# Eight-head attention on unpadded q and k in 32-row TensorE tiles, with one load ring

## The chip, the cores and the metric

The kernel runs on the 8 cores of one Trainium2 chip, and no core talks to another: each takes 16 of the 128 graphs. The metric is the device time of the slowest core in microseconds (us). Five engines work beside each other and meet at semaphores: TensorE (PE, matmuls), VectorE (DVE), ScalarE (ACT), GpSimd (POOL) and SyncE (SP), which here only starts transfers (DMA).

## The reference, cut to what matters

Each graph has 128 nodes with 128 features and a 0/1 adjacency. Four layers follow one another, each on the layernormed, relu'd x and with a residual:

```python
h = relu(layernorm(x)); x = x + gated_graph(h, adj)          # 3 GRU steps
h = relu(layernorm(x)); x = x + additive_attention_rows(h, adj)
h = relu(layernorm(x)); x = x + additive_attention_columns(h, adj)
h = relu(layernorm(x)); x = x + transformer_block(h, adj)    # the last stage

# transformer_block, 8 heads of 16 features
allowed = (adj > 0) | (adj.T > 0) | eye
q, k, v = split(h @ Wqkv.T + bqkv)
s = where(allowed, (q / 4) @ k.T, -inf)                      # per head, 128x128
y = layernorm(h + softmax(s) @ v @ Wo.T + bo)
out = layernorm(y + relu(y @ W1.T + b1) @ W2.T + b2)
```

## The kernel before, in words

**Tiling.** A core's 16 graphs form 4 sets of 4 graphs (`SETS`, `G`). A set's features are 128 rows by 512 columns (`NB`), which is one PSUM bank; the eight banks are called A to H. The order of each engine's instructions is written out by hand in `write_engines`; nothing is reordered, and an engine that waits holds all that is written behind it.

**Loading.** SP's queue carries x of sets 0 and 1, adj of sets 0 and 1 in one transfer of 512 KB, then x and adj of sets 2 and 3, and behind them the constant copies: the zero-filled q buffer is copied seven times and the k buffer three times (`fill_others`, L207 and L210, 512 KB each). ACT's queue carries `gru_pack` (579 KB, the GRU's weights), `pack` (1030 KB) and `row_pack` (384 KB). At the start PE folds GRU weights together (`fold_gates`, L221) and turns the first features (L163); DVE makes the adjacency for PE (L452) and splits the folded weights (L234, L236).

**Projection for the last stage.** Per set, PE makes q, k (L1015, L1019) and v (L1025) and the mask of barred pairs. ACT rounds q and k to f16 (L1049) and copies that high part once more (L1055), DVE makes the low part (L1073). SP stores the three parts in DRAM scratch (L955) and fetches them back (L964), so that each head has its 16 features three times, beside each other, as rows of one stack: high, high and low for q, high, low and high for k. With two rows for a shift a head takes 50 rows, and two heads stand in one 128-row buffer. One matmul of 128 rows then gives a head's scores to the precision of three f16 products.

**Attention units.** A unit is one graph and one parity, that is four heads, with one bank of 128x512 scores. There are 8 units in a set, 32 in all (`UNITS`, `ALL_UNITS`).
- By query: a bar matmul (L1126, the barred pairs as a large negative number) and four score matmuls (L1132) fill bank A or B in turn; DVE takes each query's maximum (L1234).
- After the eighth unit of a set the maxima are turned (`turn_top`, L1158, bank B), negated and split in two f16 parts (L1243, L1245), and SP copies them into the two shift rows of q (L1116).
- By key: the same matmuls with the operands exchanged fill bank C, D or E, with the shift now inside them; ACT takes the exponential (L1212).
- `weigh` (L1182) multiplies with v, eight small matmuls of 17 columns to 128, since v is f32 with a column of ones, in four column tiles of the array; `evacuate` (L1251) copies the pair of units to SBUF, `turn_back` (L1192) turns it, `divide` (L1256, L1258) divides by the sums.

**Order.** 13 units are asked by query (`START`) before the first goes by key, and later 13 ahead of it (`AHEAD`), so that the shift is back from its way through DRAM queues in time. The first pieces of the FFN stand between the last units, from unit `HEAD` = 20 on: on PE `turn_ctx` (L1382) and `project_ctx` (L1389) for sets 0 and 1 and `turn_y(0)`; on DVE a table of pieces, `head`. Behind unit 31 come the FFN slots of the four sets (hidden layer from L1405 on, second layer, layernorms).

Of the kernel before, what the change touches and what calls it, by code (L numbers as in the profile page):

```python
# [9 lines left out]
P = 128  # L10
# [9 lines left out]
PAIRS = HEADS // 2  # L20
DFF = 4 * P
# [147 lines left out]
def weights(nc, mk, io, w, banks, q, k):  # L169
# [5 lines left out]
    ident_ready, keys_set, queries_set = sem("ident_ready"), sem("keys_set"), sem("queries_set")  # L175
    keys_in, queries_in = sem("keys_in"), sem("queries_in")
# [4 lines left out]
    def load(act):  # L181
        act.dma_start(gru_pack[:], io["gru_pack"]).then_inc(gru_in, 16)
        act.dma_start(w["pack"][:], io["pack"]).then_inc(pack_in, 16)
        act.dma_start(w["row_pack"][:], io["row_pack"].partition_broadcast(P)).then_inc(rows_in, 16)
# [14 lines left out]
    def fill_first(pool):  # L199
        pool.memset(q[0][0][:], 0.0).then_inc(queries_set, 1)  # L200
        pool.memset(k[0][:], 1.0).then_inc(keys_set, 1)

    def fill_others(sp):

        sp.wait_ge(queries_set, 1)
        for n in range(1, 2 * SETS):
            sp.dma_start(q[n // 2][n % 2][:], q[0][0][:]).then_inc(queries_in, 16)  # L207
        sp.wait_ge(keys_set, 1)
        for m in range(1, SETS):
            sp.dma_start(k[m][:], k[0][:]).then_inc(keys_in, 16)  # L210
# [60 lines left out]
    parts.gate_biases, parts.wake, parts.load, parts.constants, parts.fill_first = gate_biases, wake, load, constants, fill_first  # L271
    parts.fold_gates, parts.fold_scores, parts.gate_weights = fold_gates, fold_scores, gate_weights
    parts.folded_gates, parts.score_weights, parts.other_weights = folded_gates, score_weights, other_weights
    parts.hidden_weights, parts.ident_ready, parts.fill_others = hidden_weights, ident_ready, fill_others
    parts.keys_in, parts.queries_in = keys_in, queries_in
# [6 lines left out]
def gated_graph(nc, mk, io, w, x_sb, adj, norm, wt, banks):  # L282
# [13 lines left out]
    x_in, adj_in = mk.per_set("x_in"), [sem("adj_in0"), sem("adj_in1")]  # L296
# [152 lines left out]
    def vector(dve):  # L449
        def adjacency(m):  # L450
            dve.wait_ge(adj_in[m // STREAMS], 16)
            nc.vector.tensor_scalar(columns_of(A, m), columns_of(adj, m), 0, None, ALU.not_equal).then_inc(A_ready, 1)  # L452
# [32 lines left out]
        def run():  # L485
            moments(nc, dve, norm, GRU, x_of(GRU))
# [84 lines left out]
def additive_attention(nc, mk, w, x_sb, adj, barred, norm, hT, hT_ready, gru, banks):  # L571
# [335 lines left out]
    def gpsimd(pool):  # L907
        def mask(m):
            pool.wait_ge(gru.adj_in[m // STREAMS], 16)
            nc.gpsimd.tensor_scalar(columns_of(barred, m), columns_of(adj, m), 0, MASKED, ALU.is_le,  # L910
                                    ALU.mult).then_inc(barred_ready, 1)
# [17 lines left out]
def project(nc, mk, w, norm, links, hT, hT_ready, wt, att, scr, q, k, v, h, barred, banks):  # L929
# [6 lines left out]
    RING = 3  # L936
    qk16 = [[mk.sb(f"{n}{i}", [P, 3, NB], F16) for i in range(RING)] for n in ("q16", "k16")]
    LOW, HIGH2 = (1, 2), (2, 1)
# [896 lines left out]
```

## Time and profile before

| | us |
|---|---|
| median of 3 runs (lowest to highest) | 264.92 (264.63 to 266.27) |
| the profiled execution, slowest core | 263.2 |
| its span on core 5, first to last instruction | 261.4 |
| the other cores' spans | 255.6 to 260.5 |
| PE / DVE / ACT / POOL busy on core 5 | 83% / 78% / 52% / 34% |
| first exponential / last exponential of the attention | 173.28 / 215.77 |
| first matmul of the FFN's hidden layer | 217.04 |

The profile is of one execution on its slowest core, core 5; its times count from the span's first instruction. "Granted clock" is the share of TensorE's full speed (2.4 GHz) that the throttle gave in a stretch: 1.00 is the upper level, 0.50 the lower one (1.2 GHz).

### The profile page before, as it was taken

The page shows a single profiled execution, that of the slowest core. Times are in us where ns is not written, and L with a number is a line of the kernel's source. Part 1 is how long each engine was busy: PE and PEld are TensorE (multiplying, and loading weights), DVE is VectorE, ACT ScalarE, POOL GpSimd, SP SyncE. Part 2 cuts the span into 40 slices and gives each one's busy share as a digit, 9 for nine tenths or more (in the row PEclk, how much of TensorE's full clock was granted, in tenths as well). Part 3 has the DMA queues.
Part 4 walks back from the last instruction along what each step waited for, and adds up shares of the span by engine and source line. Part 5 has one row for each costly group of instructions (what it writes and reads, how often), then busy time and mean ns, then how long its engine had stood idle before and what let it go on. Part 6 is the DMA issues. An engine that isn't in the chain of part 4 may idle for free.

```text
span 261.4 us, 4690 instructions; the slowest of 8 cores (255.6 to 261.4 us)
## 1 busy us (share of the span) xinstructions
PE 216.5 (83%) x1652; PEld 135.9 (52%) x1652; DVE 204.2 (78%) x599; ACT 135.0 (52%) x292; POOL 87.8 (34%) x89
## 2 busy tenths in 40 slices
PE   5489898889998867778789966699999999977780
PEld 1144544445443555657676543366666666773670
DVE  0577999998989795687999956387776487999983
ACT  1026655566565673888879951253435555422230
POOL 8110434332275841113111397000000053472641
PEclk9658999999999998999999999799999999997996
DMA  5989910000000000000000498863000000000111
GB/s 124 281 175 418 393 48 0 3 0 1 3 1 0 0 3 0 0 3 3 1 0 3 142 240 208 139 186 60 3 3 3 4 3 3 0 3 38 43 41 41
DMA packets 8216, 17.09 MB, mean 65 GB/s; under 512 B 1280, under 2 KB 4608, under 8 KB 8064
## 3 DMA queue, kind: packets, MB, share of 16 engines
q1 hardware_dynamic: 7760, 14.75, 20.1%
q10 hardware_dynamic: 432, 2.04, 2.9%
q8 instruction: 13, 0.21, 0.4%
q14 instruction: 11, 0.09, 0.1%
HBM read 7.28 MB, written 4.19 MB: 44 GB/s over the span
## 4 chain that ended last, share of the span: by engine, by line
PE 31%; DVE 30%; DMA 12%; issue 11%; ACT 9%; SPq 2%; POOL 2%; DVEq 1%; POOLq 0%; ACTq 0%
DMA adj<-in_adj 6%; DMA k_scratch<-proj_k 4%; DVE ffn_xo L1542 4%; DVE norm_z L153 3%; ACT att_probs L733 3%; DVE gru_rn L504 3%; DVE gru_state L534 3%; DVE gru_split L462 2%; PE bankH L1192 2%; DVE gru_kept L529 2%; PE bankF L1182 2%; DMA k<-k_scratch 2%; PE bankG L1182 2%; SPq L964 2%; DVE gru_split L460 1%
## 5 line engine op out<-in xcount | busy, mean ns | idle before, releaser
L142 POOL TENSOR_TENSOR norm_rstd<-norm_vareps,minus_half 128x4 f32<-128x4 f32 x16 | 16.3, 1018 | 52.6 <-DVE norm_vareps L128 52.6
L142 POOL TENSOR_TENSOR ffn_norm_rstd<-ffn_norm_vareps,minus_half 128x4 f32<-128x4 f32 x4 | 4.1, 1032 | 53.5 <-DVE ffn_norm_vareps L128 53.5
L118 DVE BATCH_NORM_STATS2 norm_stats<-x_sb 128x6 f32<-128x128 f32 x64 | 13.9, 280 | 9.4 <-DMA x_sb<-in_x 9.1
L551 POOL TENSOR_TENSOR gru_zh<-gru_z,gru_state 128x512 f32<-128x512 f32 x8 | 10.2, 1270 | 21.3 <-ACT gru_z L433 21.3
L1234 DVE TENSOR_REDUCE attn_top<-bankA 128x4 f32<-128x512 f32 x16 | 11.0, 685 | 8.0 <-PE bankA L1132 7.6
L1234 DVE TENSOR_REDUCE attn_top<-bankB 128x4 f32<-128x512 f32 x16 | 11.0, 686 | 5.0 <-PE bankB L1132 4.9
L153 DVE TENSOR_SCALAR norm_z<-x_sb,norm_mv,norm_rstd 128x128 f32<-128x128 f32 x48 | 14.2, 359 | 0.8 <-POOL norm_rstd L142 0.7
L551 POOL TENSOR_TENSOR gru_zh<-gru_z,gru_first 128x512 f32<-128x512 f32 x4 | 5.1, 1268 | 22.9 <-ACT gru_z L433 22.9
L1542 DVE SCALAR_TENSOR_TENSOR ffn_xo<-ffn_centred,ffn_rstd,ffn_lifted 128x128 f32<-128x128 f32 x16 | 11.6, 776 | 1.2 <-DVE ffn_centred L1529 1.2
L1126 PE MATMUL bankA<-barred,minus_ident 128*128 128x512 bf16 x16 | 6.3, 396 | 5.9 <-DMA k<-k_scratch 5.1
L440 ACT ACTIVATE gru_n<-gru_arg,b_in 128x512 f32<-128x512 f32 x12 | 8.7, 722 | 3.1 <-DVE gru_arg L508 3.0
L1212 ACT ACTIVATE attn_probs<-bankE 128x512 f32<-128x512 f32 x10 | 6.0, 597 | 8.3 <-PE bankE L1132 8.3
L1459 ACT ACTIVATE ffn_hidden<-bankC,pack 128x512 f32<-128x512 f32 x4 | 2.7, 687 | 14.3 <-PE bankC L1410 14.3
L1212 ACT ACTIVATE attn_probs<-bankD 128x512 f32<-128x512 f32 x11 | 6.6, 597 | 6.9 <-PE bankD L1132 6.9
L1212 ACT ACTIVATE attn_probs<-bankC 128x512 f32<-128x512 f32 x11 | 6.6, 597 | 6.3 <-PE bankC L1132 6.3
L1435 PE MATMUL bankG<-pack,ffn_hidden 128*128 128x128 f32 x80 | 9.8, 275 | 0.0
L1435 PEld LDWEIGHTS bankG<-pack,ffn_hidden 128*128 128x128 f32 x80 | 9.6, 192 | 0.2
L430 ACT ACTIVATE gru_r<-bankD,b_rz 128x512 f32<-128x512 f32 x6 | 4.1, 688 | 10.6 <-PE bankD L344 10.6
L529 DVE TENSOR_TENSOR gru_kept<-gru_keep,gru_n 128x512 f32<-128x512 f32 x12 | 8.2, 687 | 1.5 <-ACT gru_n L440 1.2
L1353 POOL TENSOR_TENSOR ffn_rstd<-ffn_vareps,minus_half 128x4 f32<-128x4 f32 (+1 forms) x5 | 4.5, 907 | 14.1 <-DVE ffn_vareps L1523 14.1
L430 ACT ACTIVATE gru_r<-bankC,b_rz 128x512 f32<-128x512 f32 x6 | 4.1, 688 | 9.2 <-PE bankC L344 9.2
L534 DVE TENSOR_TENSOR gru_state<-gru_kept,gru_zh 128x512 f32<-128x512 f32 x12 | 8.3, 692 | 0.1
(336 smaller groups left out, 699.2 us busy)
## 6 DMA issues: line engine op xcount, KB each, us to landing
q<-q SPq DMA_DIRECT2D x7, 512.0 KB, 17.7
k<-k SPq DMA_DIRECT2D x3, 512.0 KB, 16.3
q_scratch<-proj_q SPq DMA_DIRECT2D x4, 384.0 KB, 4.0
k_scratch<-proj_k SPq DMA_DIRECT2D x4, 384.0 KB, 4.4
q<-q_scratch SPq DMA_DIRECT2D x8, 192.0 KB, 4.6
k<-k_scratch SPq DMA_DIRECT2D x8, 192.0 KB, 4.7
pack<-in_pack ACTq DMA_DIRECT2D x1, 1030.5 KB, 12.0
x_sb<-in_x SPq DMA_DIRECT2D x4, 256.0 KB, 14.1
```

The lines of the kernel that those rows point to most:

```text
L118: nc.vector.bn_stats(norm.stats[i % 2][:, g, :], x[:, graph(g)])
L142: nc.gpsimd.tensor_tensor(norm.rstd[s][:], norm.vareps[s][:], w["minus_half"][:], ALU.pow).then_inc(norm.rstd_ready, 1)
L153: inst = nc.vector.tensor_scalar(z[:, graph(g)], x[:, graph(g)], norm.mv[s][:, g, 0:1], norm.rstd[s][:, g:g + 1], ALU.subtract, ALU.mult)
L440: nc.scalar.activation(n[s][:], arg[s][:], ACT.Tanh, bias=w["b_in"][:], scale=1 / GATE_SCALE).then_inc(n_ready, 1)
L529: nc.vector.tensor_tensor(kept[s][:], keep[s][:], n[s][:], ALU.mult).then_inc(kept_done, 1)
L534: nc.vector.tensor_tensor(state[s][:], kept[s][:], zh[s][:], ALU.add).then_inc(state_ready, 1)
L551: nc.gpsimd.tensor_tensor(zh[s][:], z[s][:], h_of(k, s)[:], ALU.mult).then_inc(zh_ready, 1)
L1182: inst = nc.tensor.matmul(o_b[go % 2][32 * j:32 * j + HD + 1, par * P:(par + 1) * P], v[:, go, 2 * j + par, :], probs[n % RING][:, graph(j ...
L1212: nc.scalar.activation(probs[n % RING][:], s2_b[n % RING][:], ACT.Exp).then_inc(probs_ready, 1)
L1234: nc.vector.reduce_max(out, s1_b[u % 2][:].rearrange("p (a n) -> p a n", a=PAIRS), AX.X).then_inc(top_ready, 1)
L1435: inst = nc.tensor.matmul(out_bank(f, g)[:, graph(g)], hidden[s][:, b, graph(g)], w["Wff2_T"][:, b, :], start=first and b == 0 and g == gr ...
L1542: inst = nc.vector.scalar_tensor_tensor(out=xo[s][:, graph(g)], in0=centred2[s][:, graph(g)], scalar=rstd2[s][:, g:g + 1], in1=lifted[s][: ...
```

## The change

q and k are no longer stacked. A unit becomes half a set (two graphs) and one pair of heads, and so four blocks of 128x128: two graphs by two parities. A pair of heads takes 32 rows of q and k as the projection left them. Since both heads of a pair stand in the same 32 rows, DVE makes two masked copies of q, one per parity, in which the other head's rows are zero (two `tensor_scalar` of 128x1024 f16 per set, in `lows`). A block's scores are three matmuls of 32 rows (high by high, high by low, low by high), so a unit has 12 instead of 4. Four units go together: two by query and two by key, in two pairs of heads each, and their matmuls alternate over the four row tiles of the array (`all_scores`).

The shift no longer goes through SP. DVE spreads the maxima of a set to 128 columns (a copy of 128x128), PE turns them, DVE casts and combines them to one f16 tile, and per keyed unit four more matmuls of 32 rows add it (`shifts`), with a constant `select` as the other operand. DRAM scratch, constant copies, the second copy of the high part on ACT and POOL's two fills (1.80 us each) go. `evacuate`, `turn_back` and `divide` work on four units at a time: 8 copies of 128x512 instead of 16 of 128x256, 8 times four transposes, 8 reciprocals with two multiplications.

PE takes two units per step. `AHEAD` is 10, and with it `HEAD` becomes 23. All loads stand in SP's queue: x0, `gru_pack`, x1, adj0, adj1, `pack`, `row_pack`, x2, x3, adj2, adj3, with a transfer per set for adj. DVE makes a few marks from the identity at the start, ACT makes `select`.

```diff
     def load(sp):
-        for half in range(TURNS):
-            sets = slice(half * STREAMS * G, (half + 1) * STREAMS * G)
-            for m in range(half * STREAMS, (half + 1) * STREAMS):
-                sp.dma_start(graphs_of(x_sb, m), graphs_of(io["x"], m)).then_inc(x_in[m], 16)
-            sp.dma_start(adj[:, sets], io["adj"][:, sets]).then_inc(adj_in[half], 16)
+        nodes_in(0)
+        wt.load_gates(sp)
+        nodes_in(1)
+        edges_in(0)
+        edges_in(1)
+        wt.load_rest(sp)
...
     def vector(dve):
         def lows(p):
...
+            for par in range(2):
+                nc.vector.tensor_scalar(q[p][par][:], q16[p % 2][:], w["head_mark"][:, par:par + 1], None,
+                                        ALU.mult).then_inc(heads_ready, 1)
...
+        def score(bank, n, j, term, by_query):
+            (m, half, pair), (g, par), (a, b) = at(n), block(j), HI_LO[term]
+            rows, nodes = slice(Q * pair, Q * (pair + 1)), graph(2 * half + g)
+            left, right = q[m][par][rows, a, nodes], k[m][rows, b, nodes]
+            if not by_query:
+                left, right = right, left
+            return nc.tensor.matmul(bank[:, graph(j)], left, right, start=False,
+                                    stop=j == 3 and term == len(HI_LO) - 1)
...
+        def all_scores(asked, keyed):
+
+            sides = [(s1_b[n % 2], n, True) for n in asked] + [(s2_b[n % RING], n, False) for n in keyed]
+            for j in range(4):
+                for term in range(len(HI_LO)):
+                    for bank, n, by_query in sides:
+                        inst = score(bank, n, j, term, by_query)
...
+        def scores(first, ahead):
+            for n in (first, first + 1):
+                await_key(n)
+                bar(s2_b[n % RING], n)
+            asked = bar_queries(ahead)
+            shifts(first)
+            all_scores(asked, (first, first + 1))
...
         def maxima(n):
...
+            if u == UNITS - 1:
+                after(dve, top_mm, m)
+                dve.wait_ge(top_ready, n + 1)
+                nc.vector.tensor_copy(spread[:], top[m][:].unsqueeze(2).broadcast_to([P, PAIRS, 4, BLOCKS_OF_PAIR])
+                                      ).then_inc(spread_ready, 1)
...
         def unit(n):
-            if 2 <= n <= SETS * UNITS and n % 2 == 0:
-                evacuate(n // 2 - 1)
-            if n >= 4 and n % 2 == 0:
-                divide(n // 2 - 2)
+            if 4 <= n <= ALL and n % 4 == 0:
+                evacuate(n // 4 - 1)
+            if n >= 6 and n % 4 == 2:
+                divide((n - 6) // 4)
...
-    FIRST, START, AHEAD = 9, 13, 13
+    AHEAD = 10
     HEAD = ALL_UNITS - AHEAD + 1
...
-            t.queries(0, 8)
             p.queries(SETS - 1)
-            t.queries(8, 9)
             p.keys(SETS - 1)
-            t.queries(9, 10)
+            t.queries(0, 2)
             p.values(SETS - 1)
-            t.queries(10, 12)
+            t.queries(2, 4)
             p.mask(SETS - 1)
-            t.queries(12, START)
+            t.queries(4, AHEAD)
             for n in range(ALL_UNITS + 1):
-                t.queries(queries_by(n), queries_by(n + 1))
-                t.unit(n)
+                if n % 2 == 0:
+                    if n < ALL_UNITS:
+                        t.scores(n, n + AHEAD)
+                    if n > 0:
+                        t.weigh(n - 2)
+                        t.weigh(n - 1)
+                    if n >= 6 and n % 4 == 2:
+                        t.turn_back((n - 6) // 4)
```

PE in the middle of the attention, before: one unit by query, one by key and one weighed follow each other.

```order
L1126 MATMUL bankA<-barred,minus_ident 128x512
L1132 MATMUL bankA<-k,q 128x128 x4
L1126 MATMUL bankE<-barred,minus_ident 128x512
L1132 MATMUL bankE<-q,k 128x128 x4
L1182 MATMUL bankF<-attn_probs,v 17x128 x4
L1126 MATMUL bankB<-barred,minus_ident 128x512
L1132 MATMUL bankB<-k,q 128x128 x4
```

PE there after: the end of one step's 48 score matmuls over four banks, the two weighed units, and the start of the next step.

```order
L1136 MATMUL bankA<-k,q 128x128
L1136 MATMUL bankB<-k,q 128x128
L1136 MATMUL bankE<-q,k 128x128
L1136 MATMUL bankC<-q,k 128x128
L1219 MATMUL bankF<-attn_probs,v 17x128 x8
L1126 MATMUL bankD<-barred,minus_ident 128x512
L1126 MATMUL bankE<-barred,minus_ident 128x512
L1126 MATMUL bankA<-barred,minus_ident 128x512
L1126 MATMUL bankB<-barred,minus_ident 128x512
L1144 MATMUL bankD<-attn_shift,select 128x128
L1144 MATMUL bankE<-attn_shift,select 128x128
```

Both banks of maxima now fill at the same time, and both are read before the next two fill.

DVE where a set's maxima are complete, before (bank B holds the turned maxima when L1243 reads it).

```order
L1234 TENSOR_REDUCE attn_top<-bankB 128x4
L1251 COPY attn_oT<-bankF 128x256
L1256 RECIPROCAL attn_inv<-bankH 128x8
L1258 TENSOR_TENSOR ctx<-bankH,attn_inv 128x2x4x16
L1243 TENSOR_SCALAR attn_shift<-bankB 32x128
L1245 SCALAR_TENSOR_TENSOR attn_shift<-bankB,attn_shift 32x128
L1234 TENSOR_REDUCE attn_top<-bankA 128x4
```

DVE there after.

```order
L1261 TENSOR_REDUCE attn_top<-bankB 128x4
L1266 COPY attn_spread<-attn_top 128x128
L1283 COPY attn_oT<-bankF 128x512
L1275 CAST attn_rounded<-bankB 128x128
L1277 SCALAR_TENSOR_TENSOR attn_shift<-attn_rounded,low_mark,bankB 128x128
L1261 TENSOR_REDUCE attn_top<-bankA 128x4
```

The copy to `spread` has come in ahead of PE's transpose, and a copy of 512 columns stands ahead of the cast.

DVE at the hand-over to the FFN, before.

```order
L153 TENSOR_SCALAR ffn_norm_z<-ffn_y,ffn_norm_mv,ffn_norm_rstd 128x128 x4
L1251 COPY attn_oT<-bankG 128x256
L1256 RECIPROCAL attn_inv<-bankH 128x8
L1258 TENSOR_TENSOR ctx<-bankH,attn_inv 128x2x4x16
L1474 TENSOR_TENSOR ffn_y<-bankB,h 128x512
L118 BN_STATS ffn_norm_stats<-ffn_y 128x6 x4
L1251 COPY attn_oT<-bankF 128x256
L1256 RECIPROCAL attn_inv<-bankH 128x8
L1258 TENSOR_TENSOR ctx<-bankH,attn_inv 128x2x4x16
L1496 CAST ffn_ysplit<-ffn_yT 128x512
L1498 TENSOR_TENSOR ffn_ysplit<-ffn_yT,ffn_ysplit 128x512
```

DVE there after.

```order
L1288 RECIPROCAL attn_inv<-bankH 128x16
L1291 TENSOR_TENSOR ctx<-bankH,attn_inv 128x128 x2
L155 TENSOR_SCALAR ffn_norm_z<-ffn_y,ffn_norm_mv,ffn_norm_rstd 128x128 x4
L1505 TENSOR_TENSOR ffn_y<-bankB,h 128x512
L1283 COPY attn_oT<-bankG 128x512
L120 BN_STATS ffn_norm_stats<-ffn_y 128x6 x4
L1527 CAST ffn_ysplit<-ffn_yT 128x512
L1529 TENSOR_TENSOR ffn_ysplit<-ffn_yT,ffn_ysplit 128x512
```

The FFN's pieces stand three units later against the attention: the first `norm_z` now stands behind the last but one division, and the last copy of weighed values (bank G) stands between it and the split of y.

## Rows read from the trace of the kernel before

**Rows 1.** Span and granted clock of two cores.

```profile
core 0: 255.7 us, clock 0.980
core 5: 261.4 us, clock 0.947
```

**Rows 2.** Windows of core 5: length, busy of each engine, clock, DMA share, GB/s.

```profile
0.00:9.00 9.00, 3.58 (x4) 1.18 (x4) 0.00 (x0) 1.28 (x1) 5.80 (x14) 0.96 0.70 152
9.00:20.00 11.00, 8.91 (x30) 4.47 (x31) 8.48 (x36) 1.92 (x4) 2.08 (x2) 0.50 0.90 235
```

**Rows 3.** Timeline of the start: start, duration, what, idle time before it and releaser.

```profile
9.39 1.62 PE L221 MATMUL bankA<-wt_gru_pack 128*128 128x384 f32 x2 [4.26 <-DMA wt_gru_pack<-in_gru_pack]
...
12.98 1.12 PE L163 MATMUL bankC<-ident,norm_z 128*128 128x128 f32 x4 [0.70 <-DVE norm_z L153]
...
17.23 0.43 DVE L452 TENSOR_SCALAR gru_A<-adj 128x512 f16<-128x512 int32 x1 [1.11 <-DMA adj<-in_adj]
```

**Rows 4.** Timeline of the projection and of the first units by query.

```profile
144.67 1.08 PE L1015 MATMUL bankF<-hT,pack 128*128 128x512 f32 x2
...
155.05 0.39 PE L1126 MATMUL bankA<-barred,minus_ident 128*128 128x512 bf16 x1 [1.08 <-DMA k<-k_scratch]
...
165.59 0.61 PE L1126 MATMUL bankA<-barred,minus_ident 128*128 128x512 bf16 x1 [4.05 <-DMA k<-k_scratch]
```

**Rows 5.** Timeline of three maxima in a row, banks A, B and A again.

```profile
155.70 0.69 DVE L1234 TENSOR_REDUCE attn_top<-bankA 128x4 f32<-128x512 f32 x1 [2.74 <-PE bankA L1132]
...
156.31 0.68 DVE L1234 TENSOR_REDUCE attn_top<-bankB 128x4 f32<-128x512 f32 x1
...
157.10 0.69 DVE L1234 TENSOR_REDUCE attn_top<-bankA 128x4 f32<-128x512 f32 x1
```

**Rows 6.** Timeline of PE in the middle of the attention.

```profile
178.65 0.44 PE L1192 MATMUL bankH<-ident,attn_oT 128*128 128x128 f32 x2
...
178.92 0.38 PE L1126 MATMUL bankA<-barred,minus_ident 128*128 128x512 bf16 x1
...
179.14 0.39 PE L1132 MATMUL bankA<-k,q 128*128 128x128 f16 x4
...
179.36 0.38 PE L1126 MATMUL bankE<-barred,minus_ident 128*128 128x512 bf16 x1
...
179.58 0.39 PE L1132 MATMUL bankE<-q,k 128*128 128x128 f16 x4
...
179.89 0.41 PE L1182 MATMUL bankF<-attn_probs,v 128*17 128x128 f32 x8
```

**Rows 7.** The eight matmuls of one `weigh` by source line: shortest, median and longest, ns.

```profile
L1182 PE MATMUL bankF<-attn_probs,v x8: 272/278/284, 179.9 to 180.0; 128*17 128x128 f32 x8
```

**Rows 8.** Timeline of ACT: the exponentials of units 0, 20 and 30.

```profile
173.28 0.60 ACT L1212 ACTIVATE attn_probs<-bankC 128x512 f32<-128x512 f32 x1 [0.63 <-PE bankC L1132]
...
201.09 0.60 ACT L1212 ACTIVATE attn_probs<-bankE 128x512 f32<-128x512 f32 x1 [0.29 <-PE bankE L1132]
...
214.52 0.60 ACT L1212 ACTIVATE attn_probs<-bankC 128x512 f32<-128x512 f32 x1
```

**Rows 9.** Timeline where the maxima of set 1 are turned.

```profile
175.88 0.28 PE L1158 MATMUL bankB<-ident,attn_top 128*32 128x128 f32 x1
...
176.29 0.27 DVE L1243 TENSOR_SCALAR attn_shift<-bankB 32x128 f16<-32x128 f32 x1
```

**Rows 10.** Timeline of the FFN's pieces and its first slot.

```profile
204.08 1.06 PE L1389 MATMUL bankA<-pack,ffn_ctxT 128*128 128x128 f32 x8
...
213.92 0.87 DVE L118 BATCH_NORM_STATS2 ffn_norm_stats<-ffn_y 128x6 f32<-128x128 f32 x4
...
217.04 0.59 PE L1405 MATMUL bankC<-ffn_ysplit,Wff 128*128 128x512 f16 x2
...
219.41 1.10 DVE L153 TENSOR_SCALAR ffn_norm_z<-ffn_y,ffn_norm_mv,ffn_norm_rstd 128x128 f32<-128x128 f32 x4
...
221.58 0.69 DVE L1474 TENSOR_TENSOR ffn_y<-bankA,h 128x512 f32<-128x512 f32 x1 [1.07 <-PE bankA L1389]
```

More of the change, by code:

```diff
@@ L164, in turn_z, with weights @@
     inst.then_inc(norm.z_turned, 1)
-def weights(nc, mk, io, w, banks, q, k):
+def weights(nc, mk, io, w, banks):
     sem = mk.sem
@@ L485, in run @@
         def run():
+            wt.marks(dve)
             moments(nc, dve, norm, GRU, x_of(GRU))
@@ L1123, in tensor, with bar @@
     def tensor(pe, proj):
-        def scores(bank, m, u, by_query):
-            g, par = u // 2, u % 2
-            nc.tensor.matmul(bank[:], w["minus_ident"][:], graphs_of(barred, m)[:, g:g + 1].broadcast_to([P, HALF, P]),
+        def bar(bank, n):
+            m, half, _ = at(n)
+            nc.tensor.matmul(bank[:].rearrange("p (g r n) -> p g r n", g=2, r=2), w["minus_ident"][:],
+                             graphs_of(barred, m)[:, 2 * half:2 * half + 2].unsqueeze(2).broadcast_to([P, 2, 2, P]),
@@ L1127, in scores @@
                              start=True, stop=False)
-            for pair in range(PAIRS):
-                left, right = q[m][par][:, pair, graph(g)], k[m][:, pair, graph(g)]
-                if not by_query:
-                    left, right = right, left
-                inst = nc.tensor.matmul(bank[:, graph(pair)], left, right, start=False, stop=pair == PAIRS - 1)
-            return inst
-        def by_query(n):
+        def score(bank, n, j, term, by_query):
[6 more added lines that the diff above has]
+                                    stop=j == 3 and term == len(HI_LO) - 1)
@@ new lines, in shifts @@
+        def shifts(first):
+            for j in range(4):
+                for n in (first, first + 1):
+                    m, half, pair = at(n)
+                    rows = slice(Q * pair, Q * (pair + 1))
+                    nc.tensor.matmul(s2_b[n % RING][:, graph(j)], w["select"][rows, 4 * half + j, :],
+                                     shift[m][rows, :], start=False, stop=False)
+        def all_scores(asked, keyed):
+            sides = [(s1_b[n % 2], n, True) for n in asked] + [(s2_b[n % RING], n, False) for n in keyed]
+            for j in range(4):
+                for term in range(len(HI_LO)):
+                    for bank, n, by_query in sides:
+                        inst = score(bank, n, j, term, by_query)
+                        if j == 3 and term == len(HI_LO) - 1:
+                            inst.then_inc(s1_mm if by_query else s2_mm, 1)
@@ L1189, in turn_back @@
                 pe.wait_ge(proj.barred_ready, SETS)
-            after(pe, ctx_ready, go)
-            for half in range(2):
-                inst = nc.tensor.transpose(turn_b[:, graph(half)], oT[go % 2][:, graph(half)], w["ident"][:])
+            after(pe, ctx_ready, 2 * go)
+            for pair in range(PAIRS):
+                inst = nc.tensor.transpose(turn_b[:, graph(pair)], oT[go % 2][:, graph(pair)], w["ident"][:])
             inst.then_inc(o_turned, 1)
-        def unit(n):
-            if n < SETS * UNITS:
-                by_key(n // UNITS, n % UNITS)
-            if 0 < n <= SETS * UNITS:
-                weigh(n - 1)
-            if n >= 4 and n % 2 == 0:
-                turn_back(n // 2 - 2)
         parts = Parts()
-        parts.queries, parts.unit = queries, unit
+        parts.queries, parts.scores, parts.weigh, parts.turn_back = queries, scores, weigh, turn_back
         return parts
```

282 lines of the change are left out of this document (130 added, 152 removed).

## The prediction, made before the changed kernel ran

> **What bounds the kernel now.** I read the cores first, since the time is the slowest one's: core 5 needs 261.4 us at a granted clock of 0.947, core 0 255.7 us at 0.980 [rows 1]. The profiled execution took 263.2 us, the median is 264.92; I work on core 5's span and add 1.7 us at the end.
>
> Then the windows of the start, which show transfers and the lower clock together: to 9 us 152 GB/s, from 9 to 20 us 235 GB/s at clock 0.50 [rows 2]. The timeline says who waits for them: PE waits 4.26 us for `gru_pack`, then 0.70 us for `norm_z`, and DVE waits 1.11 us for adj [rows 3].
>
> The constant copies and the trip through DRAM look costly, but they only matter where somebody waits. PE waits 1.08 us before the first unit and 4.05 us before the second set's first unit [rows 4]. The latter wait is early in the attention, when queries run ahead; what counts is when the exponentials come. They start at 173.28, 201.09 and 214.52 us for units 0, 20 and 30 [rows 8]: 1.39 us per unit up to unit 20, then 1.34. In that stretch PE is never idle by its timeline [rows 6]: bar 0.22, four scores 0.22, the same by key, `weigh` about 0.35, and two transposes 0.27 every other unit. So PE's row of starts bounds the attention, and DVE's maxima fit beside it.
>
> **The start: -3.5 us.** x0 and `gru_pack` are 835 KB and now first in one queue. At about 195 GB/s (152 GB/s over 9 us, of which the first 2 move nothing) they take 4.3 us and, with a microsecond for completion, land near 7.4 instead of about 9.3: -1.9. The 0.70 us for `norm_z` go, as x0 lands before the weights, and so does the 1.11 us for adj [rows 3], whose part for set 0 now is 256 KB behind 1.1 MB and lands near 10. That is 3.7; the marks on DVE give back 0.2. Bounds: 2.0, if the queue gives the rate of 0 to 9 us as it stands, and 4.5. POOL's fills go too; nobody waited for them.
>
> **To the first exponential: +0.5 us.** PE ends the masks of set 2 at about 154.0, where it then waits 1.08 us [rows 4]. It now does q and k of set 3, 1.08 and about 1.0 us, and the first two units, ready at 157.5. But DVE stands behind `lows` of set 3, whose k arrives at about 157.0 (ACT's pass of 0.6 behind PE), and the heads. The two copies with `head_mark` are new and in no row. The nearest is L452, 128x512 to f16 in 0.43 us [rows 3]; twice the columns is 0.43 to 0.86 each. I take the upper end, as POOL works then: 157.0 + 0.74 (a low part) + 1.72 = 159.5 for the first maximum, against 155.70 [rows 5]. The heads of sets 0 to 2 fall in DVE's idle 2.74 us ahead of that row.
>
> Then the alternation of the two engines. Two maxima take 1.29 us, since the second starts 0.61 after the first and lasts 0.68 [rows 5]. Bank A can be barred while B is read; B's bar (0.22) begins about 0.06 behind the second maximum. Both banks' matmuls alternate, so neither is ready until all are: a mode change 0.09 (from a unit's scores to `weigh` 0.31 us pass for 0.22 of work [rows 6]), 24 matmuls in two row tiles, and 0.2 until the next maximum. If the two tiles overlap, a pair costs the 0.055 of one 128x128 (0.22 for four [rows 6]): 0.66. One round is 1.29 + 0.06 + 0.22 + 0.09 + 0.66 + 0.2 = 2.5 us. Before, two units were asked in 1.40 (155.70 to 157.10 [rows 5]). Four such rounds, one set's turning (1.3, below) and a double step (2.9, below) are 14.3: the first exponential is at 173.8, against 173.28. The gain of the vanished 4.05-us wait and of three units less is spent on slower rounds.
>
> **Ten double steps: +5.4 us.** A step of two units by query and two by key: two maxima 1.29, 0.06, B's bar 0.22, mode 0.09, eight shift matmuls in two row tiles 0.22, twelve groups of four score matmuls, 0.2. All hangs on a group's price g. It lies between 0.056, perfect overlap, and 0.224, none. The nearest row of tiles is `weigh`, in column tiles: the eight last 0.278 each and 0.41 together [rows 6, 7], so the last starts 0.13 after the first, and a group of four costs at most 0.13, where one full f32 matmul of 128 columns takes 0.11 (L1389: eight in 1.06, the last of 0.27 [rows 10]). The ratio is 1.2; I take g = 0.065. Then twelve are 0.78 and the step 2.87. Weighing (0.6 to 0.7), two bars by key (0.44) and mode changes lie beside the maxima; with four transposes (0.44) every other step they are 0.25 longer than these, so such a step is 3.1. Mean 3.0, ten are 30.0.
>
> Two sets' turnings lie in it. Each is a chain: spread copy 0.30, transpose 0.28 and 0.06, cast 0.28, combination 0.3 (L1158 took 0.28 and L1243 started 0.41 behind it [rows 9]), 0.06 to B's bar: 1.3; the copy of 512 columns ahead of the cast (0.69, as a maximum) outlasts the transpose by 0.3: 1.6. Before, the turned maxima cost 0.4 between other work. Sum 33.2, against 27.8 (173.28 to 201.09 [rows 8]): +5.4.
>
> "TensorE: Matmul & The Clock Gate" of the Trainium skill (Packing small matmuls) measured 3.07 times for four row tiles of 512 columns. By that rule, as an estimate, g would be 0.073 and the total 1.0 us higher; no row here shows four row tiles.
>
> **Units 20 to 30: +1.9 us.** There are no queries beyond unit 31, so no lock step. First 2.9 (the last maxima and their spread stand in PE's way by `turn_top`), then four steps of PE's own work: two bars 0.44, shifts 0.22, 24 scores 0.67, two weighed 0.6, transposes 0.22: 2.15. The FFN's pieces are 0.5 and 0.9 twice (L1389 lasts 1.06 [rows 10]), 2.8; waits for the last shift 1.0. Together 15.3, against 13.43 [rows 8].
>
> **Hand-over: +6.1 us.** Before, the hidden layer's first matmul came 2.52 us after exponential 30 [rows 8, 10]. Now `norm_z` of set 0 stands behind the division of units 24 to 27. From exponential 30: two weighed and four transposes 1.25, division 0.85 (three operations of about 0.27), `norm_z` 1.10 [rows 10], PE's turn 0.4, then weighing 30 and 31 to 4.5. DVE: the copy from bank G 0.69, statistics 0.87 [rows 10], cast 0.43, low part 0.69: 7.2. That is +4.7. The second term is set 2: its sum came 4.54 after the first hidden matmul (217.04 to 221.58 [rows 10]). Now the last division comes first, so set 1's variance, POOL's root (1.0) and `norm_z` begin later, and the sum comes at 5.95: +1.4. From there the rest is unchanged.
>
> **Sum.** -3.5 + 0.5 + 5.4 + 1.9 + 6.1 = +10.4: span 271.8, execution 273.6, median 275.3. Free are the removed DMAs, ACT's copies (ACT waits before each exponential) and fewer evacuations (same columns).
>
> **Rivals.**
> 1. *Row tiles run one after another.* g is 0.224, +19.1 in the ten steps, +3 in the rounds and +3 at the end: about 300. For it only that no row shows the overlap; against it, `weigh`.
> 2. *The start of each matmul with its weight load is the limit.* At a column group's 0.13 [rows 6, 7] the ten steps cost 7.8 more: 283. At half of that excess, 279. By the same page's rule on starts (Back-to-back issue gap: never below about 25 ns), as an estimate, g would be 0.10 and the total about 279.5. Against that rule: `weigh` starts its eight within 0.13 us, 19 ns apart.
> 3. *The other side: no lock step, maxima run beside the scores.* Place: the rounds and the ten steps. If PE found its bank free each time, a round would be bound by DVE at 1.36 and a step by PE at 2.6: the first exponential at 159.5 + 8.3 = 167.8 (-5.5), then 26.0 (-1.8, turnings inside). With -3.5, +1.9 and +6.1 the sum is -2.8: 262.1. It decides where a score matmul into A starts before the maximum of B ends. The order speaks against it.
> 4. *The clock.* If every core comes to core 0's 0.980, since PE is busy earlier and doesn't wait 4.05 us, the slowest gains 5.7 [rows 1]: 269.6. With one of the hand-over's terms also gone it would be within 1% of before. For it: the clock of 0.50 from 9 to 20 us [rows 2]; against it, PE was busy 8.91 of 11 us there and still had the lower level.
> 5. *The hand-over is hidden* (weighing and copies earlier than by my chain): 269.2; together with the clock 263.5, no change.
>
> **How the numbers follow.** Forecast with its bounds (268 to 280) 0.60; rival 1 0.07; rival 2 0.13; rival 3 and better still 0.08; clock, hand-over and low ends together 0.12, of which half stays within 1% and some is below. 1% is about what a measurement of this kernel can tell from no change. Faster by over 1%: 0.13; within 1%: 0.12; slower: 0.75. The range of 262 to 286 leaves out rival 1 and half of rival 3; the forecast's own range is 268 to 280.
>
> **What the profile will show.** L221 starts near 7.5 and DVE's adjacency (L473) without a wait. First maximum near 156.0 (159.5 less 3.5), maxima in pairs 2.5 apart. First exponential near 170.3, unit 20 at 203.5, unit 30 at 219; hidden matmul near 226. The group of four row tiles starts 0.065 apart. If groups are 0.10 or more apart, rival 2 holds; if maxima of A start beside scores of B, rival 3. I would be wrong most of all if the heads are cheap and the hand-over's chain isn't followed, for then 8 of the 10.4 us are gone.

## The result, and the profile after

The changed kernel takes 280.17 us (median of 4 runs, 279.33 to 280.58), the kernel before 264.77 us (4 runs). The ratio is 1.0577, 95% interval 1.0512 to 1.0642: 5.8% slower. The forecast was 275.3 us, slower, in a range of 262 to 286: direction and range hold, the size is 4.9 us short, just above the forecast's own bounds of 268 to 280. The ratio of each experiment below is against the kernel before as it ran beside it, at 265.5 to 266.1 us; times of different experiments compare to about 1 us.

The cores are all slower and have all lost clock, against [rows 1]:

```profile
core 1: 278.8 us, clock 0.918
core 5: 274.8 us, clock 0.938
```

For a table by stage I took the same marks on each core's timeline and then the median over the eight cores. The marks are the first aggregation (L372, after L393), the first exponential of the additive attention, the first maximum, exponentials 0, 20 and 30, the hidden layer's first matmul, set 2's sum, and the span's end. The forecast changes are those of the prediction, which went by core 5; the other columns are medians over the cores. us from the mark ahead:

| to | before | forecast change | after | POOL late | awake | pieces earlier | before, ring |
|---|---|---|---|---|---|---|---|
| first aggregation | 18.4 | -3.5 | 14.9 | 15.4 | 15.5 | 15.1 | 15.5 |
| additive attention | 76.7 | 0 | 76.7 | 76.7 | 76.7 | 76.7 | 76.5 |
| first maximum | 57.8 | +3.8 | 65.2 | 60.9 | 65.0 | 65.0 | 58.7 |
| exponential 0 | 16.5 | -3.3 | 17.3 | 16.6 | 14.9 | 17.6 | 16.7 |
| exponential 20 | 27.8 | +5.4 | 31.7 | 31.4 | 31.4 | 31.6 | 27.8 |
| exponential 30 | 13.4 | +1.9 | 15.2 | 15.2 | 15.2 | 15.6 | 13.4 |
| hidden layer | 2.5 | +4.7 | 6.7 | 6.2 | 6.1 | 2.3 | 2.5 |
| set 2's sum | 4.5 | +1.4 | 7.3 | 7.2 | 5.6 | 5.3 | 4.6 |
| end | 40.2 | 0 | 41.1 | 41.4 | 41.5 | 40.1 | 40.3 |

(The last four columns are experiments, below.) The measured changes add up to 18 us and not to the 15.4 of the device times, mostly because the profiled execution of the kernel before was the fastest of its four and that of the changed kernel one of the slowest.

The start, against [rows 3], on core 1: the weights come 0.7 us earlier than on core 5 before, the waits for `norm_z` and adj are gone, and the first aggregation stands at 15.96 instead of 18.82.

```profile
8.70 1.62 PE L230 MATMUL bankA<-wt_gru_pack 128*128 128x384 f32 x2 [3.73 <-DMA wt_gru_pack<-in_gru_pack]
...
14.38 0.42 DVE L473 TENSOR_SCALAR gru_A<-adj 128x512 f16<-128x512 int32 x1
...
15.96 0.61 PE L393 MATMUL bankA<-gru_A,gru_nodes 128*128 128x128 f16 x8 [0.43 <-DVE Wc L245]
```

The stretch ahead of the first maximum, core 1, against [rows 4, 5]. `norm_z` of set 3 lasts 2.54 us while POOL works on h, and the two masked copies of set 2 1.93 (those of set 3, at 157.75, 1.63). PE waits 3.09 us for this `norm_z`, and behind the wait its granted clock is 0.50 (the last line: window, length, busy of PE, PEld, DVE, ACT, POOL, clock, DMA, GB/s; PEld is PE's loading of weights):

```profile
146.82 1.75 POOL L977 TENSOR_SCALAR h<-h 128x512 f32<-128x512 f32 x1
...
148.03 2.54 DVE L155 TENSOR_SCALAR h<-x_sb,norm_mv,norm_rstd 128x128 f32<-128x128 f32 x4
...
151.81 1.93 DVE L1073 TENSOR_SCALAR q<-proj_q,head_mark 128x1024 f16<-128x1024 f16 x2
...
159.30 0.68 DVE L1261 TENSOR_REDUCE attn_top<-bankA 128x4 f32<-128x512 f32 x1
```

```profile
150.72 0.63 PE L165 MATMUL bankD<-ident,h 128*128 128x128 f32 x4 [3.09 <-DVE h L155]
```

```profile
152.00:154.00 2.00, 2.00 (x10) 1.39 (x10) 1.75 (x2) 0.60 (x1) 2.00 (x2) 0.50 0.00 0
```

The last 10 us ahead of the first maximum have a mean granted clock of 0.83 on all eight cores; before, it was 1.00 on all eight.

The windows of core 1 show where else the clock went: in the rounds of queries ahead of exponential 0 and at the hand-over. Before, core 5 had 0.66 from 165 to 170, and 1.00 from 170 to 180 and from 215 to 235.

```profile
165.00:170.00 5.00, 2.37 (x40) 1.31 (x34) 2.80 (x5) 0.00 (x0) 0.00 (x0) 0.83 0.00 0
170.00:175.00 5.00, 4.66 (x44) 1.96 (x47) 2.68 (x6) 0.00 (x0) 0.00 (x0) 0.50 0.00 0
...
225.00:230.00 5.00, 2.10 (x20) 1.22 (x20) 3.34 (x13) 0.78 (x1) 2.54 (x2) 0.63 0.00 2
230.00:235.00 5.00, 4.36 (x15) 2.73 (x16) 1.97 (x7) 1.26 (x2) 0.00 (x0) 0.50 0.00 0
```

A double step at the upper clock, core 1, against [rows 6]. Four row tiles start within 0.03 us and the next group comes 0.056 later (median of 110 groups), as long as one 128x128 matmul took before. A maximum waits 0.84 us for them and the next step's first starts 3.01 behind it:

```profile
191.62 0.21 PE L1136 MATMUL bankD<-q,k 32*128 32x128 f16 x1
191.62 0.21 PE L1136 MATMUL bankE<-q,k 32*128 32x128 f16 x1
191.64 0.21 PE L1136 MATMUL bankA<-k,q 32*128 32x128 f16 x1
191.65 0.21 PE L1136 MATMUL bankB<-k,q 32*128 32x128 f16 x1
191.67 0.21 PE L1136 MATMUL bankD<-q,k 32*128 32x128 f16 x1
...
192.39 0.69 DVE L1261 TENSOR_REDUCE attn_top<-bankA 128x4 f32<-128x512 f32 x1 [0.84 <-PE bankB L1136]
...
195.40 0.69 DVE L1261 TENSOR_REDUCE attn_top<-bankA 128x4 f32<-128x512 f32 x1 [1.04 <-PE bankB L1136]
```

The turning of a set's maxima, against [rows 9]: spread, transpose, cast, combination, and only then B's bar. From the end of the second maximum at 196.68 it is 1.57 us.

```profile
196.79 0.23 DVE L1266 COPY attn_spread<-attn_top 128x128 f32<-128x128 f32 x1
...
197.07 0.33 PE L1186 MATMUL bankB<-ident,attn_spread 128*128 128x128 f32 x1 [0.56 <-DVE attn_spread L1266]
...
197.53 0.28 DVE L1275 CAST attn_rounded<-bankB 128x128 f16<-128x128 f32 x1
...
198.25 0.39 PE L1126 MATMUL bankB<-barred,minus_ident 128*128 128x512 bf16 x1 [0.59 <-DVE attn_shift L1277]
```

The exponentials of units 0, 20 and 30 on core 1, against [rows 8]:

```profile
176.60 0.60 ACT L1241 ACTIVATE attn_probs<-bankC 128x512 f32<-128x512 f32 x1 [12.50 <-PE bankD L1136]
...
208.45 0.60 ACT L1241 ACTIVATE attn_probs<-bankE 128x512 f32<-128x512 f32 x1 [1.92 <-PE bankC L1136]
...
223.61 0.60 ACT L1241 ACTIVATE attn_probs<-bankC 128x512 f32<-128x512 f32 x1 [2.00 <-PE bankD L1136]
```

The hand-over on core 5, where exponential 30 starts at 219.85, against [rows 10]. PE waits 1.89 us for `norm_z`, then DVE's copy waits for the last weighing and the statistics and the split follow it; the first hidden matmul lasts 1.03 for two instead of 0.59.

```profile
221.70 1.10 DVE L155 TENSOR_SCALAR ffn_norm_z<-ffn_y,ffn_norm_mv,ffn_norm_rstd 128x128 f32<-128x128 f32 x4
...
222.86 0.66 PE L165 MATMUL bankA<-ident,ffn_norm_z 128*128 128x128 f32 x4 [1.89 <-DVE ffn_norm_z L155]
...
224.29 0.69 DVE L1283 COPY attn_oT<-bankG 128x512 f32<-128x512 f32 x1 [0.89 <-PE bankG L1219]
...
226.14 1.03 PE L1436 MATMUL bankC<-ffn_ysplit,Wff 128*128 128x512 f16 x2 [1.90 <-DVE ffn_ysplit L1527]
...
233.39 0.68 DVE L1505 TENSOR_TENSOR ffn_y<-bankA,h 128x512 f32<-128x512 f32 x1
```

### The profile page after: what moved, and what is told of

The parts are those of the page before. It is cut to its first block, busy times and chain, and to the rows that moved or that the text cites. A ratio compares the mean times of both kernels' runs of the same rounds, so it can differ in the third digit from the quotient of the medians.

```text
span 278.8 us, 5890 instructions; the slowest of 8 cores (274.8 to 278.8 us)
## 1 busy us (share of the span) xinstructions
PE 226.4 (81%) x2292; PEld 143.1 (51%) x2292; DVE 210.7 (76%) x600; ACT 131.6 (47%) x285; POOL 85.5 (31%) x87
## 4 chain that ended last, share of the span: by engine, by line
DVE 40%; PE 32%; issue 12%; ACT 7%; POOL 4%; DMA 3%; DVEq 1%; POOLq 0%; SPq 0%
DVE ffn_xo L1573 3%; DVE norm_z L155 3%; DVE attn_top L1261 3%; DVE gru_split L483 3%; DMA wt_gru_pack<-in_gru_pack 3%; PE bankA L1136 3%; DVE gru_rn L526 2%; DVE gru_state L556 2%; ACT att_probs L755 2%; DVE gru_kept L551 2%; PE bankB L1126 2%; DVE h L155 2%; PE bankH L1230 2%; PE bankG L1219 2%; DVE gru_split L481 2%
## 5 line engine op out<-in xcount | busy, mean ns | idle before, releaser
L144 POOL TENSOR_TENSOR norm_rstd<-norm_vareps,minus_half 128x4 f32<-128x4 f32 x16 | 16.7, 1046 | 54.7 <-DVE norm_vareps L130 54.7
L1136 PE MATMUL bankB<-k,q 32*128 32x128 f16 x192 | 15.2, 231 | 0.0
L1136 PE MATMUL bankA<-k,q 32*128 32x128 f16 x192 | 15.2, 231 | 0.0
L1136 PEld LDWEIGHTS bankA<-k,q 32*128 32x128 f16 x192 | 12.4, 97 | 2.0 <-issue 2.0
L1136 PEld LDWEIGHTS bankB<-k,q 32*128 32x128 f16 x192 | 12.5, 97 | 0.0
L1136 PE MATMUL bankC<-q,k 32*128 32x128 f16 x132 | 9.8, 223 | 0.0
L1136 PE MATMUL bankD<-q,k 32*128 32x128 f16 x132 | 9.8, 223 | 0.0
```

The costliest lines, as they stand in the source:

```text
L144: nc.gpsimd.tensor_tensor(norm.rstd[s][:], norm.vareps[s][:], w["minus_half"][:], ALU.pow).then_inc(norm.rstd_ready, 1)
L1136: return nc.tensor.matmul(bank[:, graph(j)], left, right, start=False, stop=j == 3 and term == len(HI_LO) - 1)
```

## The experiments

**The load ring alone, in the kernel before.** `load_gates`, `load_rest` and `load` as in the change, a semaphore per set for adj.

> The kernel before with the changed kernel's load ring and nothing else (constant copies stay behind the loads). My theory: the ring is worth what the starts show: the first aggregation of set 0 began at 16.6 to 18.8 us before and at 14.5 to 16.2 after, so 2 to 3.5 us here, median 261.3 to 262.8. Rival: the gain at the start is lost to a later wait, since the constant copies now start behind 4 MB of loads; then 264 to 265.

260.35 us, ratio 0.9806 (0.9761 to 0.9850). The first aggregation comes 2.9 us earlier in the median, and one later stage gives 1.0 back, the stretch to the first maximum. The slowest core gains more than the median, 261.4 to 257.4 us, because the cores now lie between 253.7 and 257.4. The ring is the good part of the change.

**TensorE kept busy in its waits.** The added matmuls go to bank E, which is free there:

```diff
+        def stay_awake(count):
+            for _ in range(count):
+                nc.tensor.matmul(s2_b[2][:], w["identb"][:], columns_of(barred, 0), start=True, stop=True)
...
-        def bar_queries(first):
+        def bar_queries(first, awake=0):
...
+                    if n % 2 == 0:
+                        stay_awake(awake)
...
             for n in range(first, end, 2):
-                all_scores(bar_queries(n), ())
+                if n >= 4:
+                    stay_awake(3)
+                all_scores(bar_queries(n, 2 if n >= 2 else 0), ())
...
                 if n == HEAD + 8:
+                    t.stay_awake(7)
                     f.turn_y(0)
+            t.stay_awake(7)
```

> The changed kernel with idle matmuls that nobody reads, where TensorE waits in the rounds of queries ahead of the first exponential and at the hand-over to the FFN; not a wait of another engine is changed. Theory (the clock fell because TensorE stood idle in these waits: 0.50 to 0.83 from 165 to 180 us, 0.50 from 225 to 230): the granted clock stays at 1.00 in both stretches, first maximum to first exponential goes from 17.3 to about 14.5 us, exponential 30 to the second set's sum from 14 to 11.5; median 274 to 276. Rival (the lower clock hides behind DVE's maxima and costs nothing): 280, or 281 to 282 for the added matmuls.

275.77 us, 1.0391 (1.0344 to 1.0438). Core 6's windows keep the upper level:

```profile
165.00:170.00 5.00, 4.09 (x38) 1.65 (x36) 3.20 (x7) 0.00 (x0) 0.00 (x0) 1.00 0.00 0
170.00:175.00 5.00, 4.08 (x88) 2.14 (x88) 3.27 (x7) 0.72 (x2) 0.00 (x0) 1.00 0.01 3
...
225.00:230.00 5.00, 4.70 (x29) 2.50 (x26) 3.41 (x13) 2.04 (x4) 1.44 (x2) 1.00 0.01 3
```

Exponential 0 comes 14.9 us behind the first maximum instead of 17.3, and the hand-over with set 2's sum takes 11.7 instead of 14.0. So at least 4.4 us of the loss were TensorE's clock. This edit doesn't touch the fall ahead of the first maximum: the clock there stays at 0.83.

**POOL's work out of the way.**

```diff
             pool.wait_ge(norm.z_turned, PROJ + p + 1)
+            pool.wait_ge(heads_ready, 2 * SETS)
```

> The changed kernel with POOL's residual work (clamp and bias of h, 1.5 and 1.27 us per set) put off until the masked copies of q are made. Theory (DVE's norm_z 2.54 instead of 1.10 and the copies 1.63 to 1.93 instead of 0.87 per pair are POOL's doing): first maximum 2.5 to 3.5 us earlier, median 276.5 to 278. Rival (DVE is held by its operands' arrival, not by POOL): within 0.5 of 280.2.

274.47 us, 1.0342 (1.0304 to 1.0380): 5.7 us less, more than expected. The first maximum is 4.3 us earlier. On core 1:

```profile
147.03 1.11 DVE L155 TENSOR_SCALAR h<-x_sb,norm_mv,norm_rstd 128x128 f32<-128x128 f32 x4
...
149.38 0.87 DVE L1074 TENSOR_SCALAR q<-proj_q,head_mark 128x1024 f16<-128x1024 f16 x2
...
154.45 0.68 DVE L1262 TENSOR_REDUCE attn_top<-bankA 128x4 f32<-128x512 f32 x1
```

The same instructions, 1.11 instead of 2.54 and 0.87 instead of 1.93. PE waits 1.34 us for `norm_z` instead of 3.09, and its clock stays at 1.00 on all eight cores:

```profile
150.00:152.00 2.00, 2.00 (x10) 0.95 (x8) 0.25 (x1) 1.66 (x3) 0.00 (x0) 1.00 0.00 0
```

From set 3's transposes to the first unit's bar PE now needs 3.79 us instead of 5.44. On core 1 the stretch from the additive attention to the first maximum is 4.16 shorter: 1.74 up to the end of `norm_z`, 1.66 in PE's work behind it, which is the clock, and 0.76 for set 3's masked copies (0.87 instead of 1.63). The expectation had the first and the third part, and not the clock.

"SBUF — State Buffer" of the Trainium skill (SBUF: two separate sides) says that VectorE and GpSimd share a pair of ports, for which VectorE's two-port instructions and GpSimd's contend, as an exclusive lock for a whole instruction. The changed kernel's trace agrees for POOL's second pass (L979, two inputs) and not for its first (L977, one input):

```profile
151.45 1.27 POOL L979 TENSOR_TENSOR h<-h,bo_all 128x512 f32<-128x512 f32 x1
151.81 1.19 DVE L1073 TENSOR_SCALAR q<-proj_q,head_mark 128x1024 f16<-128x1024 f16 x1
```

```profile
146.82 1.75 POOL L977 TENSOR_SCALAR h<-h 128x512 f32<-128x512 f32 x1
147.64 0.47 DVE L1073 TENSOR_SCALAR q<-proj_q,head_mark 128x1024 f16<-128x1024 f16 x1
```

A masked copy that starts in L979 ends 0.28 us behind it, whenever it started. Within L977 a copy took 0.79 and the next 0.47, and both ended before the pass did, which took 1.75 instead of 1.48. All eight cores show the same. For such a pass the measurement decides: copy and pass slow each other, and the copy isn't held to the pass's end.

**The same matmuls, bank by bank.**

```diff
-            for j in range(4):
-                for term in range(len(HI_LO)):
-                    for bank, n, by_query in sides:
+            for bank, n, by_query in sides:
+                for j in range(4):
+                    for term in range(len(HI_LO)):
```

> The changed kernel with the same score matmuls in another order: all twelve of a bank, then the next bank's, so that neighbours are in the same row tile. Theory (the tiles overlap fully, a group of four costs 0.060): without overlap 48 matmuls take 2.64 instead of 0.72 per step, partly given back because maxima then run beside scores: 1.5 to 2.0 more in ten steps, 0.66 in five rounds and five last steps, 298 to 306. Rival (issue or weight loads set the pace anyway, the order is worth nothing): 280 to 284.

301.78 us, 1.1372 (1.1299 to 1.1445), inside what the theory gave, but for another reason in large part. Core 5:

```profile
178.00:190.00 12.00, 12.00 (x136) 8.65 (x134) 2.99 (x5) 2.10 (x4) 0.00 (x0) 0.50 0.00 1
...
202.00:214.00 12.00, 11.45 (x226) 8.36 (x224) 6.79 (x14) 3.58 (x6) 0.00 (x0) 1.00 0.01 1
```

At the upper level a step is 3.7 us (exponentials at 203.22 and 206.94), 0.85 more than with four tiles; for the rest of the 19 us that the ten steps lost PE was at 1.2 GHz, though busy for all 12.00 of 12.00 us. So the alternation is worth 8 to 9 us in ten steps directly, as an estimate from these two step times.

**Queries one by one ahead of exponential 0.**

```diff
-            for n in range(first, end, 2):
-                all_scores(bar_queries(n), ())
+            for n in range(first, end):
+                if n % UNITS == 0 and n > 0:
+                    turn_top(n // UNITS - 1)
+                await_query(n)
+                bar(s1_b[n % 2], n)
+                all_scores((n,), ())
```

> The changed kernel where the ten units of queries ahead of the first exponential go one by one: twelve matmuls in one row tile for bank A, then twelve for bank B, not alternating. Each bank then takes 0.66 us of scores instead of a share of 0.66 for two, but its maximum runs beside the other's scores. Theory (the rounds are a lock step, two maxima 1.29 and PE's work one behind the other, 2.5 us and more at the lower clock): TensorE sets the pace at about 1.0 us per unit and is never idle, the clock stays up, first maximum to first exponential 13 to 14 us instead of 17.3; median 276 to 277. Rival (the row tiles' overlap is worth more than the lock step costs): 1.33 instead of 0.66 of scores per pair adds 3 us, 283.

280.28 us, 1.0539 (1.0504 to 1.0573): no change, and neither theory nor rival. The stretch is 17.0 us. The rounds do go faster, 1.1 us a unit against 2.5 and more for a pair of banks, but behind the turned maxima the clock falls (core 6):

```profile
160.00:165.00 5.00, 5.00 (x61) 3.40 (x59) 2.49 (x4) 0.69 (x1) 0.00 (x0) 1.00 0.02 3
...
167.50:170.00 2.50, 2.22 (x14) 1.48 (x15) 0.86 (x3) 0.00 (x0) 0.00 (x0) 0.50 0.00 0
```

**The FFN's pieces three units earlier.**

```diff
-    HEAD = ALL_UNITS - AHEAD + 1
+    HEAD = ALL_UNITS - AHEAD - 2
```

> The changed kernel with the FFN's first pieces three units earlier, as in the kernel before (HEAD 20 instead of 23), on all three engines. Theory (the hidden layer starts 6.7 us behind exponential 30 because DVE takes norm_z behind a late division and splits y behind the last copy and the statistics): 2.5 to 4 us instead of 6.7, and the second set's sum 5 to 5.5 behind it instead of 7.3, as TensorE isn't idle; units 20 to 30 may grow by up to 1. Median 275 to 277. Rival (the pieces hold up units 20 to 30 by as much as the hand-over gains): 279 to 281.

273.52 us, 1.0282 (1.0235 to 1.0329): 6.7 us less, more than the theory gave. The hidden layer starts 2.3 behind exponential 30, as before the change (2.5), set 2's sum 5.3 behind it, the end 1.0 earlier; units 20 to 30 grow by 0.4. The hand-over was a by-product of `AHEAD`, not of the tiles.

**Three edits together** (one by one, POOL late, pieces earlier).

> The changed kernel with three edits together: queries ahead of the first exponential one by one, POOL's residual work behind the masked copies of q, the FFN's first pieces three units earlier. If each is worth what it should by itself (3.5, 5.7 measured, 4): 267 to 268. What is then left against the kernel before with the ring (260.35) would be the exchange itself: ten steps 31.4 for 27.8, units 20 to 30 15.2 for 13.4, and the masked copies. Rival (the terms overlap): 270 to 272.

269.71 us, 1.0123 (1.0087 to 1.0160), between the theory's 268 and the rival's 270. The terms of POOL and of the pieces (5.7 and 6.7, measured) would alone give 267.8, and one by one gives nothing: with the first maximum 4.3 earlier, the stretch to exponential 0 stays at 17.3, at a mean granted clock of 0.71 to 0.80.

**POOL late, pieces earlier, pairs with idle matmuls** (the first half of the awake edit).

> The changed kernel with POOL's residual work put off, the FFN's pieces three units earlier and idle matmuls in the rounds ahead of the first exponential (pairs of banks alternate as in the changed kernel). Theory (the terms add up: 5.7 for POOL, 6.7 for the pieces, 2.4 for the clock in the rounds): 265.5 to 267. Rival (as with the three edits before, where one of them gave nothing: the gain of POOL's edit and of the clock overlap): 269 to 270.

266.96 us, 1.0075 (1.0040 to 1.0110), the best form of the change, near the upper end of the theory. The stretch is 15.4 us.

**The same, one by one, with seven idle matmuls at the turning.**

> The same with the queries one by one and seven idle matmuls where a set's maxima are turned. When the queries went one by one alone, nothing was won, since the granted clock fell to 0.50 from 167.5 to 175 us, behind the wait for the turned maxima. Theory (this fall ate the gain): with the idle matmuls there the clock stays up and first maximum to first exponential is 13.5 to 14.5 us, median 264.5 to 266. Rival (one by one is no faster at the upper level either): 15 to 16 us, 266 to 268.

269.6 us, 1.0109 (0.9980 to 1.0239): open against the kernel before, and above the 264.5 to 266 of the theory. In the profiled execution seven cores take 14.5 us for the stretch, as the theory had it, and one 19.5; that one sets the time. One execution of four came to 266.1. The cores 0 and 1 run the same instructions:

```profile
160.00:165.00 5.00, 4.68 (x46) 2.72 (x45) 2.89 (x7) 0.00 (x0) 4.34 (x4) 1.00 0.00 0
```

```profile
160.00:165.00 5.00, 5.00 (x32) 2.99 (x33) 2.01 (x4) 0.00 (x0) 4.83 (x4) 0.59 0.00 0
```

**The best of the kernel before.** The ring, POOL's residual work behind the low parts of set 2, and fifteen idle matmuls ahead of the wait for set 1's q and k:

```diff
             pool.wait_ge(norm.z_turned, PROJ + p + 1)
+            pool.wait_ge(low_ready[1], SETS - 1)
...
+            if n == UNITS:
+                for _ in range(15):
+                    nc.tensor.matmul(s2_b[0][:], w["identb"][:], columns_of(barred, 0), start=True, stop=True)
```

> The kernel before with the load ring, POOL's residual work behind the low parts of set 2, and fifteen idle matmuls where TensorE waits for set 1's q and k from DRAM scratch. Theory: the ring's 2% stay, norm_z of sets 2 and 3 take 1.1 instead of 1.5, and the clock of 0.66 from 165 to 170 us goes, 1 to 2 us; median 258 to 259.5. Rival (there the wait for the transfers sets the pace, a faster TensorE only waits longer): 260.4.

258.13 us, 0.9698 (0.9666 to 0.9731): 3.0% faster than the kernel before and the fastest here. The idle matmuls stand in the wait (core 7), and 0.87 us of it is left behind them; the transfer itself lands no earlier for it:

```profile
157.93 3.40 PE L1158 MATMUL bankC<-barred,identb 128*128 128x512 bf16 x15
...
162.20 0.39 PE L1141 MATMUL bankA<-barred,minus_ident 128*128 128x512 bf16 x1 [0.87 <-DMA k<-k_scratch]
```

What is gained against the ring alone is the clock: between the first maximum and exponential 0 it is 1.00 on six cores, where it was 0.80 to 0.90 on all eight, and that stretch is 16.0 instead of 16.7 us. POOL's part and that of the idle matmuls were not run apart.

## Why the prediction was right in direction and short in size

**The start, right.** -3.5 forecast, -3.5 in the median over cores, -2.9 with the ring alone. In the median the weights came 1.4 us earlier, at 7.8 instead of 7.4 (8.7 on core 1), and the vanished waits gave 2.1 instead of 1.8.

**To the first maximum, a mis-sized term.** +3.8 forecast, +7.4 measured. A masked copy costs 0.43 by itself, the lower bound; the pair of set 3 took 1.63 beside POOL, close to the 1.72 that I had put there. What I priced too low is the collision ahead of it: I let POOL slow the copies of set 3 alone and held those of sets 0 to 2 to be hidden in DVE's idle 2.74 us. But set 1's copies stand ahead of `norm_z` of set 3, which now begins 1.2 us into POOL's pass over h instead of 0.1. There it took 2.54 us instead of 1.54 before (1.10 alone), PE waited 3.1 us for it instead of 1.0, and behind this wait the granted clock fell to 0.50, another 1.7 us that no term of the sum had. With POOL out of the way the term is +3.1.

**The rounds ahead of exponential 0, wrong by the clock.** 14.3 forecast, 17.3 measured, 14.9 with TensorE kept busy: with the term above one of the two large misses. The taking of turns was sized well (2.5 a round forecast, 2.6 in two of the rounds at the upper clock), and its side effect missed: the waits that I had put into PE's row are what the granted clock fell behind. Rival 4 had the clock with the other sign, a rise to 0.98 on every core; it fell to between 0.918 and 0.945.

**The ten steps, right with smaller sizes.** +5.4 forecast, +3.9 measured. g is 0.056, not 0.065; plain steps take 2.73, those with transposes 3.01 (forecast 2.87 and 3.1); a turning costs 1.57 from the second maximum to B's bar, as the 1.6 of the chain. Rivals 1 and 2 are out: matmuls of different row tiles start 4 to 25 ns apart, 14 in the mean. By the 3.07 times of the Trainium skill ("TensorE: Matmul & The Clock Gate", Packing small matmuls), g would have been 0.073; four tiles were 4.0 times here, and the measurement decides. The 25 ns between starts, which rival 2 took from the same page of the Trainium skill, did not hold between row tiles here either. Rival 3 is out: every first maximum of a step waits for the scores.

**Units 20 to 30, right.** +1.9 forecast, +1.8 measured.

**The hand-over, right in mechanism.** 7.2 us behind exponential 30 forecast, 6.7 measured, and the chain is the one described. The second term was 5.95, measured 7.3, with 5.6 when TensorE is kept busy: the clock again. The end had 0.9 more that I had at nothing; it goes with the pieces moved.

**The chances.** The forecast, rival 1 and rival 2 are all slower and add up to 0.80, where the prediction gave 0.75 to slower.

**The balance.** Of about 18 us in the stage medians, 4.4 are the clock in the rounds and at the hand-over, about 4.3 of the time to the first maximum are POOL's collision, 1.7 of them by the clock (its edit is worth 5.7 in all), and the place of the FFN's pieces is 6.7. These overlap; together they bring 280.2 down to 266.96. Against the kernel before with the same ring (260.35) 6 to 7 us are left: the ten steps 3.6, units 20 to 30 2.2, the stretch to the first maximum 2.1 (with the masked copies, and q and k of set 3 now ahead of the first units), set 2's sum 0.8, less 1.3 in the first rounds. But that kernel has neither POOL's work put off nor idle matmuls. With these helps on both sides it is 266.96 against 258.13, 1.0075 against 0.9698 of the kernel before, so 9 to 10 us. I take this for the new form of the units itself; no run takes the form apart further.

**The trip through DRAM.** Its removal was not run by itself. PE waited for it in two places, on core 5 1.08 and 4.05 us [rows 4], and 2.3 to 4.1 on the eight cores in the second. From the first maximum to exponential 0 the old kernel needs 16.0 us with idle matmuls in that wait, the new one 14.9 to 15.4 with TensorE kept busy. That is about 1 us, against the 3.6 that the ten steps lose; as the stretches differ in more than the trip (13 units by query against 10), its own share is not shown.

Not tried: a step where A's and B's maxima run beside scores with all four tiles in use, which needs two more banks for queries; all eight are taken.

## What to carry to other kernels

Price the removal of a transfer by the wait that ends with it, and look for what the replacement puts into an engine's row. Two engines that hand two buffers to and fro at the same time (fill both, read both) lose the overlap that one buffer at a time gives, and a wait of TensorE can be paid once more as a lower clock behind it: 3.1 us of waiting were followed here by 1.7 us of slower work. When an ahead-of-time constant such as `AHEAD` changes, look up every other place that is counted from it.

## What the runs showed of the hardware that I had not expected

Matmuls in four row tiles overlap completely at the upper clock: starts 4 to 25 ns apart, 0.056 us for a group of four, also with 128 columns and a weight load each. In order of banks the same matmuls give a step of 3.7 us instead of 2.87, and not the 4.85 that 36 more matmuls one after another would give (an estimate, at 0.055 each). The first matmuls of the four banks start at 205.13, 205.60, 206.06 and 206.53 on core 5, 0.47 apart instead of the 0.66 of twelve in a row, as the next bank's tile starts before the last one's end.

The granted clock stayed at 0.50 over 12 us in which PE was busy for 12.00, mostly with one row tile in use at a time, and was 1.00 in the same kind of work from 202 to 214 us. On two cores with the same instructions it was 1.00 and 0.59 in the same stretch. What raises it again in such work is open.

`tensor_scalar` of 128x1024 f16 takes 0.43 us alone. Beside POOL it took from 0.47 to 1.20, by which of POOL's passes it met and when: one with two inputs held it to its end, one with one input did not.
